# An audio tower with routed experts: routing constants, key products and dummy matmuls moved in the set-up

### Which function is being tuned?

```python
h = einsum(patches(x), W) + b                      # 64 sequences, 63 patches of 128 samples, 512 channels
n = layernorm(h)
Q, K, V = (n @ w for each of 3 heads)
h = h + mean_over_heads(softmax(Q K^T / sqrt(512)) V) @ fc_w.T + fc_b
xf = layernorm(h)
scores = softmax(xf @ gate_w); sel = top_k(scores + expert_bias, 2)
out = silu(xf @ sw1) * (xf @ sw3) @ sw2            # shared expert
out[token] += expert(sel)(xf[token] * score)       # 8 routed experts, silu(. w1) * (. w3) @ w2
return h + out
```

### Which lines change?

The routing constants are made by GpSimd in tile 0, behind that tile's first power, no longer in tile -1; VectorE waits for them in tile 3, no longer before tile 0. The three key products come one behind the other; the bias product stands behind the last of them, where TensorE waits for ScalarE's copies; the three folds all stand in tile -1, the first where the second was, the second with the third. Four dummy products are issued behind the mean and two behind the covariance.

```diff
@@ -21,7 +21,7 @@
 PAD_SEQ = 64
 DIM, HEADS, HID, EXPERTS, TOPK = 512, 3, 448, 8, 2
 P, LOG_P = 128, 7
-WARM_START, WARM_ROUTED = 6, 88
+WARM_START, WARM_MEAN, WARM_SQUARES, WARM_ROUTED = 6, 4, 2, 88
 TOKENS = BATCH * PAD_SEQ
 TILES = TOKENS // P
 KT = DIM // P
@@ -268,7 +268,7 @@
         s_dv = sem("s_dv")
         s_mean, s_cen, s_sps = sem("s_mean"), sem("s_cen"), sem("s_sps")
         s_ssb, s_wa, s_wae, s_gf, s_gfe = (sem(n) for n in ("s_ssb", "s_wa", "s_wae", "s_gf", "s_gfe"))
-        s_f128, s_folded = sem("s_f128"), sem("s_folded")
+        s_bias_ps, s_f128, s_folded, s_g00 = (sem(n) for n in ("s_bias_ps", "s_f128", "s_folded", "s_g00"))
 
         names = ("t_xta t_patch t_y0ps t_y0 t_vare t_var2 t_tanh t_ptlo t_ylo t_xlo t_hlo t_pt t_ptsb "
                  "t_sps t_ups t_var t_rstd t_diag t_usb t_csb t_rps t_rbc t_scps t_s1 t_mx t_nmx "
@@ -518,13 +518,13 @@
                                             out_offset=bass.IndirectOffsetOnAxis(ap=where[n][:, t, k:k + 1], axis=0),
                                             in_=entry[n][:, t, k, :], in_offset=None).then_inc(s_list[k], 16)
 
-            def token_tile(i, attend, ffn, more=True, listing=None, then=None):
+            def token_tile(i, attend, ffn, more=True, constants=False, listing=None, then=None):
 
                 a, f = i + 1, i
                 if attend:
                     pool.wait_ge(T["t_vare"], a + 1)
                     nc.gpsimd.tensor_tensor(rstd[:], varsum[:], neg_half[:], ALU.pow).then_inc(T["t_rstd"], 1)
-                if not ffn:
+                if constants:
                     routing_constants()
                 if listing is not None:
                     list_out(*listing)
@@ -547,8 +547,8 @@
 
             pool.wait_ge(s_patch, 16)
             nc.gpsimd.tensor_copy(patches[:, 0:PATCH], next_patches).then_inc(T["t_patch"], 1)
-            def group(g, listed, before):
-                token_tile(g * GROUP, True, True, listing=(g - 2, 0, (3, 4)) if before else None,
+            def group(g, listed, before, start=False):
+                token_tile(g * GROUP, True, True, constants=start, listing=(g - 2, 0, (3, 4)) if before else None,
                            then=(g - 2, 0, (5,)) if before else None)
                 token_tile(g * GROUP + 1, True, True, listing=(g - 2, 0, (6, 7)) if before else None)
                 token_tile(g * GROUP + 2, True, True)
@@ -556,7 +556,7 @@
                            then=(g - 1, 0, (2,)) if listed else None)
 
             token_tile(-1, True, False)
-            group(0, False, False)
+            group(0, False, False, start=True)
             group(1, True, False)
             with pool.Fori(2, LOOPED) as g:
                 group(g, True, True)
@@ -678,13 +678,13 @@
 
             patches_out(0)
             G_out(2)
+            act_e.wait_ge(s_bias_ps, 1)
+            A(tail_raw[0:HEADS, :], bank[3][0:HEADS, :], ACT.Copy, scale=1.0 / HEADS).then_inc(s_folded, 1)
             act_e.wait_ge(s_f128, 1)
-            A(g00_bc[:], bank[4][:, 0:HEADS], ACT.Copy)
-            A(tail_raw[0:HEADS, :], bank[3][0:HEADS, :], ACT.Copy, scale=1.0 / HEADS).then_inc(s_folded, 1)
+            A(g00_bc[:], bank[4][:, 0:HEADS], ACT.Copy).then_inc(s_g00, 1)
             act_e.wait_ge(s_folded, 1)
             act_e.wait_ge(s_const, 1)
             A(tail_hl[0:TAIL, 0, :], tail_raw, ACT.Copy).then_inc(w_hi, 1)
-            F_hi(0)
 
             def exponentials(b, tiles=GROUP):
                 act_e.wait_ge(r_ez, b + 1)
@@ -704,7 +704,7 @@
                         ins = A(U[:, h, :], bank[1][:, h * P:(h + 1) * P], ACT.Identity, bias=g_col[:, h:h + 1])
                     ins.then_inc(T["t_usb"], 1)
                     if not ffn:
-                        F_hi(1)
+                        F_hi(0)
                 if ffn:
                     act_e.wait_ge(T["t_xn"], f + 1)
                     act_e.wait_ge(T["t_acc"], f)
@@ -722,6 +722,7 @@
                                 accum_out=esum[:, h:h + 1])
                     ins.then_inc(T["t_exp"], 1)
                     if not ffn:
+                        F_hi(1)
                         F_hi(2)
                 if ffn:
                     act_e.wait_ge(T["t_h1ps"], f + 1)
@@ -975,7 +976,7 @@
                     dve.wait_ge(T["t_patch"], a + 1)
                     dve.wait_ge(T["t_sps"], a + 1)
                     if not ffn:
-                        dve.wait_ge(s_folded, 1)
+                        dve.wait_ge(s_g00, 1)
                     V.tensor_tensor(c_sb[:], bank[0][:, P + A1:P + A1 + HEADS], g00_bc[:], ALU.add).then_inc(T["t_csb"], 1)
                     step("t_var", a, V.tensor_tensor_reduce(out=dots[:], in0=bank[0][:, P:P + A1], in1=patches[:],
                                                             scale=1.0, scalar=0.0, op0=ALU.mult, op1=ALU.add,
@@ -983,7 +984,6 @@
                     V.tensor_scalar(varsum[:], varsum[:], s00e[:, 0:1], None, ALU.add).then_inc(T["t_vare"], 1)
                 if not ffn:
                     tail_lo()
-                    F_lo(0)
                 if before:
                     add_stream(i - 1, first)
                 if attend:
@@ -1014,7 +1014,7 @@
                     dve.wait_ge(T["t_rm"], a + 1)
                     V.tensor_scalar(nmx[:], mx[:], rscale[:, 0:1], -1.0, ALU.mult, ALU.mult).then_inc(T["t_nmx"], 1)
                     if not ffn:
-                        F_lo(1)
+                        F_lo(0)
                 if in_hole is not None:
                     in_hole()
                 if attend:
@@ -1027,6 +1027,7 @@
                                               winv[q].unsqueeze(2).broadcast_to([PAD_SEQ, HEADS, SEQ]), ALU.mult)
                     ins.then_inc(T["t_mixw"], 1)
                     if not ffn:
+                        F_lo(1)
                         F_lo(2)
                 if ffn:
 
@@ -1091,11 +1092,13 @@
                 token_tile(g * GROUP + 2, True, True, u=2,
                            in_hole=(lambda: route_places(g - 1, 0)) if chosen else None,
                            in_gap=(lambda: route_entries(g - 1, 0)) if chosen else None)
-                token_tile(g * GROUP + 3, True, True, u=3,
-                           in_gap=lambda: route_shift(g, g * GROUP + GROUP - 1))
+                def shift():
+                    if start:
+                        dve.wait_ge(s_const, 2)
+                    route_shift(g, g * GROUP + GROUP - 1)
+                token_tile(g * GROUP + 3, True, True, u=3, in_gap=shift)
 
             token_tile(-1, True, False, before=False)
-            dve.wait_ge(s_const, 2)
             group(0, False, start=True)
             with dve.Fori(1, LOOPED) as g:
                 group(g, True)
@@ -1244,18 +1247,23 @@
 
 
             pe.wait_ge(s_ones, 1)
-            for n in range(WARM_START):
-                MM(bank[7][:, 0:P], ones[:], ones[:], start=True, stop=True)
+            def keep_busy(times):
+                for n in range(times):
+                    MM(bank[7][:, 0:P], ones[:], ones[:], start=True, stop=True)
+
+            keep_busy(WARM_START)
             pe.wait_ge(s_tok, 32)
             for k in range(KT):
                 ins = MM(bank[0][:, 0:A1], ones[:], A_T[:, k, :], start=k == 0, stop=k == KT - 1)
             ins.then_inc(s_mean, 1)
+            keep_busy(WARM_MEAN)
             pe.wait_ge(s_cen, 1)
             for k in range(KT):
                 MM(bank[1][:, 0:A1], A_T[:, k, 0:P], A_T[:, k, :], start=k == 0, stop=k == KT - 1)
             for k in range(KT):
                 ins = MM(bank[2][:, 0:1], ones[:], bc2[:, k:k + 1], start=k == 0, stop=k == KT - 1)
             ins.then_inc(s_sps, 1)
+            keep_busy(WARM_SQUARES)
             pe.wait_ge(s_ssb, 1)
             for n in range(3 * HEADS * KT):
                 m, db = n // KT, n % KT
@@ -1354,7 +1362,7 @@
                         ins = MM(bank[1][:, h * P:(h + 1) * P], GT[:, h, :], PT[:], start=True, stop=True)
                     ins.then_inc(T["t_ups"], 1)
                     if not ffn:
-                        product_F(1)
+                        product_F(0)
 
                 def scores():
                     if attend:
@@ -1390,6 +1398,7 @@
                         rank_products(LOOPED + 4, to=1)
                 else:
                     scores()
+                    product_F(1)
                     product_F(2)
                 if attend:
                     if not ffn:
@@ -1427,15 +1436,15 @@
                                   lambda: pe.wait_ge(T["t_hlo"], f + 1)).then_inc(T["t_ops"], 1)
 
             product_G(0)
-            for k in range(KT):
-                MM(bank[3][0:HEADS, :], qkvA[:, 2 * HEADS:3 * HEADS, k, P], fcT_sb[:, k, :],
-                   start=k == 0, stop=k == KT - 1)
             product_G(1)
             pe.wait_ge(s_gfe, 1)
             pe.wait_ge(s_const, 1)
             transpose_patches(0)
-            product_F(0)
             product_G(2)
+            for k in range(KT):
```

(3 more changed lines are left out.)

### Where does the old version spend its time?

The page is one execution under the profiler, slowest core; times in us unless marked ns, Lnnn a source line. Parts: engine busy times, 40 slices in busy tenths (PEclk is TensorE's granted clock), DMA queues, the critical chain, the costliest instruction groups (busy, mean ns, idle before and its releaser), DMA issues.

```text
span 1179.7 us, 22267 instructions
## 1 busy us (share of the span) xinstructions
PE 1142.8 (97%) x6551; PEld 986.9 (84%) x6552; DVE 596.9 (51%) x1649; ACT 357.3 (30%) x886; POOL 444.7 (38%) x604
## 2 busy tenths in 40 slices
PE   9989999999999999998899999999999999999985
PEld 8858888888888887887788888888888888888874
DVE  0346777777777777777333333333333333333322
ACT  1234444444444444443112121221212122121211
POOL 3123334444444445454233334333333433333321
PEclk9989999999999999998899999999999999999988
DMA  9415555555578874553593333333883333333493
GB/s 337 185 38 187 189 188 188 187 187 187 187 253 310 312 245 170 175 180 130 198 334 65 63 62 62 62 64 64 251 253 62 62 62 63 64 63 68 100 342 65
DMA packets 73914, 184.77 MB, mean 157 GB/s; under 512 B 10140, under 2 KB 31160, under 8 KB 69654
## 3 DMA queue, kind: packets, MB, share of 16 engines
q1 hardware_dynamic: 55574, 146.08, 35.5%
q0 software_dynamic: 18304, 38.24, 17.4%
HBM read 101.62 MB, written 82.64 MB: 156 GB/s over the span
## 4 chain that ended last, share of the span: by engine, by line
PE 86%; DMA 4%; DVE 4%; issue 2%; POOL 1%; SPq 1%; ACT 1%; DVEq 0%; POOLq 0%; ACTq 0%
PE bank L1293 16%; PE bank L1294 15%; PE bank L1297 14%; PE bank L1311 11%; PE bank L1315 6%; PE bank L1303 3%; PE bank L1267 3%; PE bank L1477 2%; DMA slots<-cutting 2%; PE bank L1316 2%; PE bank L1354 2%; PE bank L1312 2%; PE bank L1348 1%; PE bank L1403 1%; DMA ring<-expert_parts 1%
## 5 line engine op out<-in xcount | busy, mean ns | idle before, releaser
L1293 PE MATMUL bank<-ring,xnT_hl 128*128 x560 | 212.2, 379 | 7.5 <-DMA ring<-expert_parts 5.4
L1294 PE MATMUL bank<-ring,xnT_hl 128*128 x560 | 205.0, 366 | 0.0
L1206 DVE TENSOR_TENSOR hT_hl<-bank,hT_hl 128x512 fp32r<-128x512 f32 x70 | 48.4, 692 | 198.7 <-ACT hT_hl L784 198.7
L784 ACT ACTIVATE hT_hl<-bank 128x512 fp32r<-128x512 f32 x70 | 42.0, 600 | 346.4 <-PE bank L1304 346.4
L536 POOL TENSOR_TENSOR blk_hl<-cutting,blk_hl 128x1408 fp32r<-128x1408 f32 x31 | 99.6, 3212 | 114.0 <-ACT blk_hl L734 106.8
L1297 PE MATMUL bank<-ring,xnT_hl 128*128 x560 | 136.0, 365 | 0.0
L1293 PEld LDWEIGHTS bank<-ring,xnT_hl 128*128 128x128 f32 x560 | 106.5, 190 | 17.6 <-issue 8.4
L1311 PE MATMUL bank<-ring,hT_hl 128*128 x420 | 115.0, 409 | 0.9 <-ACT hT_hl L784 0.9
L1294 PEld LDWEIGHTS bank<-ring,xnT_hl 128*128 128x128 f32 x560 | 106.5, 190 | 8.8
L1297 PEld LDWEIGHTS bank<-ring,xnT_hl 128*128 128x128 f32 x560 | 106.1, 189 | 7.1
L1293 PE MATMUL bank<-shared,xnT_hl 128*128 128x456 f32 (+1 forms) x256 | 102.3, 399 | 0.5 <-ACT xnT_hl L699 0.5
(11 more groups left out here) (256 smaller groups left out, 2296.0 us busy)
## 6 DMA issues: line engine op xcount, KB each, us to landing
expert_parts<-blk_hl SPq DMA_DIRECT2D x32, 1408.0 KB, 5.8
ring<-expert_parts SPq DMA_DIRECT2D x64, 448.0 KB, 8.7
cutting<-in_wpack SPq DMA_DIRECT2D x32, 704.0 KB, 7.6
ring<-expert_parts SPq DMA_DIRECT2D x24, 512.0 KB, 11.0
xn_rows<-xn SPq DMA_DIRECT2D x32, 256.0 KB, 5.3
rows_out<-acc SPq DMA_DIRECT2D x32, 256.0 KB
fold<-in_WqT SPq DMA_DIRECT2D x3, 1024.0 KB, 8.7
fold<-in_WkT SPq DMA_DIRECT2D x3, 1024.0 KB, 17.9
```

What stands on the lines that cost most here:

```text
L784: A(rhT_hl[:, 0], bank[3][:].rearrange("p (k t) -> p k t", k=KT), ACT.Copy).then_inc(R["e_htsb"], 1)
L1206: V.tensor_tensor(rhT_hl[:, 1], bank[3][:].rearrange("p (k t) -> p k t", k=KT), part(rhT_hl, 0), ALU.subtract).then_inc(R["e_hlo"], 1)
L1293: MM(dst, x[0], w[0], start=start and n == 0, stop=False)
L1294: MM(dst, x[0], w[1], start=False, stop=False)
```

### What were the times without the change?

| what | value |
|---|---|
| the profiled execution's own time | 1181.48 us |
| its span in the profile | 1179.7 us |
| TensorE busy | 1142.8 us (97%) |
| TensorE idle before the covariance products (L1255), before the weight products (L1267) | 1.4 us, 0.4 us |
| granted TensorE clock, 12 to 47 us, 47 to 62, 62 to 72 | 1.00, 0.99, 0.84 |
| granted TensorE clock, 72 to 82 us, 82 to 92, 92 to 102 | 0.85, 0.81, 1.00 |
| GpSimd on the routing constants (L474 to L507) | 72.09 to 79.98 us |
| weight split on GpSimd in the first tile (L536) starts | 91.41 us, after 8.68 us idle |

### What was expected?

TensorE was taken as the engine on the chain in the set-up and first token tile, and nearly full in later tiles. Gains 2.3 + 0.5 + 0.8 + 0.9 = 4.5 us gave 1173.9 us; range 1169.5 to 1178.0.

### Did it help?

Run time stayed within half a per cent, down by 0.45%.

The kernel with the change takes 1173.01 us (median of 16 runs, 1170.85 to 1176.3) against 1177.78 us before (16 runs, 1174.3 to 1181.86): a ratio of 0.9955, 95% interval 0.9943 to 0.9968, so 4.8 us are gained.

A forecast was written before the change was run, and what follows sets the result against it.

The forecast's parts named there:

- The constants, forecast at 2.3 us: Before the first normalised tile: without GpSimd's routing constants the power follows the variance, so TensorE's transposes start 2.3 us earlier.
- The constants fall off the chain in tile 0: Tile 0: the constants, about 7.9 us behind the next tile's first power, end near 88 us, before the weight split.
- The order, forecast at 0.5 us: Set-up, last key product to row product: 0.49 us of TensorE idle time goes, now under the bias product.
- the risk that key products in a row bring the clock down: Strongest way to slower, with full dummy cost and constants delaying tile 0: clock drops into the folds; about 1182 us, slower 0.04.
- The dummies, forecast at 0.8 us: Set-up waits of 1.38 and 0.43 us: up to 1.2 us lost, about 2 us back if the clock rises earlier.
- the reading that the mean and covariance products run at half pace: Set-up: 8 records take 2.10 us against 288 in 35.27 us at nearly the same width.
- The shorter hole spares low clock, forecast at 0.9 us: After TensorE's idle time before the first normalised transposes: part of the 0.81 clock spared, at most 1.9 us, counted 0.9.

### Why was the prediction right, and where a step of it was not?

The forecast was a gain of 4.5 us, to 1173.9 us from the 1178.38 of three runs; measured were 4.8 us, 1173.01 against 1177.78. The main cause is the move of the routing constants off GpSimd's path to the first normalisation, 2.3 us on the chain; the dummies come second. Of the four terms two held, that of the dummies was mis-sized on a wrong reading, and that of the low clock behind the hole isn't borne out.

**The constants, forecast at 2.3 us: right, and the largest part.** GpSimd had made them ahead of the power that the first normalised tile waits for, though the variance was ready. Eight kernels were measured, with every combination of the change's three parts (constants, product order, dummies). In all four that make the constants in tile 0, TensorE reaches the transposes of the first normalised tile 7.31 to 7.39 us behind the last fold; in all four that make them earlier, 9.67 to 9.71. That is 2.33 us on the chain, with no overlap between the two groups. The times agree: as ratios to the kernel before, 0.9974 with the move and 0.9995 without it on the mean of four kernels each, 2.5 us with about 1 us of uncertainty. With the constants put back alone, all else as in the change, the kernel took 1176.07 us, a ratio of 0.9992 in place of 0.9955.

**The constants fall off the chain in tile 0: right, with little slack.** They were expected to end near 88 us, about 8.7 us behind the first normalised transposes, and before the split of the routing weights can start. In the kernel with the change they end at 83.82 us, 8.9 us behind those transposes, and the split starts at 84.37. With constants and order but no dummies the slack was gone: ScalarE's copy, for which the split waits, was done at 86.15 us, the constants ended at 87.46 and the split started only at 87.42 (the two spans touch). There the granted clock stayed at 1.00 through tile 0, so the tile reached its split sooner; at 14.67 us it was still the shortest of the eight. Tile 0 did not get longer elsewhere either: 15.90 to 16.09 us with the constants in it, 15.94 to 16.63 without.

The Trainium skill, in "GPSIMD Engine Reference", section 1 Specifications, has GpSimd's memory interfaces shared with VectorE, with contention for some of VectorE's instructions. The traces show little of it: under the constants VectorE's three score operations took 0.67 us, as before, and the scaling of the maxima grew from 0.23 to 0.31. With constants and order alone, where VectorE's weighting of the scores (two inputs) met GpSimd's one product, it took 0.83 us against 0.72 before, and GpSimd's product 0.59 against 0.40.

**The order, forecast at 0.5 us: the size is right in the trace, and not resolved in the time.** The forecast took out an idle time of 0.49 us before the row product. At full pace, the stretch from the weight products to the last fold takes 22.90 us in the new order and 23.48 in the old: 0.58 us. The forecast named the risk that key products in a row bring the clock down. Without dummies that happened in both kernels with the new order (26.1 us, granted clock 0.50), with dummies in neither (22.90). But the clock also fell to the low level with the old order in two of its four profiles (25.2 us), one with dummies and one without, so the fall isn't the order's alone. What decides it stays open. In time the order is worth 0.6 us on the mean, with about 1 us of uncertainty.

**The dummies, forecast at 0.8 us: mis-sized, by a wrong mechanism.** The step that failed is the reading that the mean and covariance products run at half pace, so that dummies cost up to 1.2 us and may bring the clock up earlier, for about 2 us. That held for the one execution profiled. In the three other kernels without dummies the covariance products already ran at full pace (1.16 us). What these kernels lost came later: behind the wait of 1.39 us before the covariance products, the granted clock fell to 0.50 at about 9.3, 9.0 and 8.7 us, during the one-column products that follow them and ahead of the second wait (0.45 us, before the weight products). It stayed there into the weight products, whose 288 records took 33.8 to 35.3 us. In the four kernels with dummies the weight products ran at full pace throughout: 32.5 to 32.7 us without the waits for a matrix, 2.2 us less on the mean. The six dummies took 1.75 to 2.25 us, not 3.0, and nearly all of it inside the waits. So what the runs show in place of the 0.8 us is a clock that was kept up, in four kernels of four, at next to no cost. Whether the four dummies behind the mean do this alone, since the fall came ahead of the second wait, was not tried.

The size is less sure. By the times the dummies are worth 1.8 us on the mean of four kernels against four, with about 1 us of uncertainty. The weight products end at 43.42 us on the mean with dummies and 45.11 without, 1.7 us earlier, but the single ends overlap (42.32 to 44.67 against 43.59 to 46.80). Of these 1.7 us, 0.7 lie in earlier starts, part of which comes from mean products that ran faster ahead of the dummies (1.18 and 1.46 us in two of the four kernels, 1.73 to 2.09 elsewhere), and so from chance. The end of the last fold is 3.3 us earlier on the mean with dummies (66.42 to 67.57 us against 67.08 to 71.96), because the new order kept its pace only with them; that dummies near 9 us do this 40 us later isn't shown.

The Trainium skill, in "TensorE: Matmul & The Clock Gate", section "What's actually happening", puts it so that "the default state is throttled, and activity releases the throttle", and gives two states, 1.2 and 2.4 GHz. The traces agree: the first 12 records took 2.93 us in all eight kernels, 0.24 us each, where the dummies, of the same size, took 1.06 us for 8 in the kernel with the change. Stretches stand at 0.50 or 1.00, and at values between only where they can hold a transition.

**Why the gain of the dummies is not larger.** The third query matrix takes part of it back. With all three parts TensorE was ready for it at about 16.5 us and waited 2.88 us, until 19.39; with order and dummies it waited 1.84 us, until 18.48; with constants and dummies 0.34, until 17.66; with dummies alone it passed at about 17.2 without a wait. Of the 2.2 us that the weight products save, these waits take 1.3 on the mean. The transfers are issued from 1.85 us in all of them, so the landing itself moved by some 2 us, and most of the 2.88 us belongs to that one execution; why it moved stays open.

**The shorter hole spares low clock, forecast at 0.9 us: not shown.** Tile 0 took 15.69 us on the mean with the shorter hole and 16.24 without. One kernel (14.67) makes most of the difference, the only one of the eight whose granted clock stayed at 1.00 there; the other three lie at 15.90 to 16.09, against 15.94 to 16.63. In these three a hole of 1.60 us, behind one of 0.53, still brought the clock to 0.50.

So the terms read 2.3, 0.6, about 1.8 and 0 to 0.6 in place of 2.3, 0.5, 0.8 and 0.9. The sum came out right in part by luck, as two errors cancel: the clock was saved, but behind the set-up's first wait and hardly behind the hole.

### What carries over to other kernels?

Look at what an engine does just before the operation that the others wait for: work with a late deadline, such as constants, belongs behind it, and its last user should carry the wait. Fill a wait of TensorE with dummies where the next long stretch of products would otherwise start at the low clock, but see first what that stretch waits for next, since a transfer can take the lead back (here 1.3 of 2.2 us). One profile is one execution: where the clock rises or falls in it is not a property of the kernel until several profiles show it.

### What was not expected of the hardware?

The granted clock of a stretch can read full while the products are slow. The busy time by stretch of the kernel before:

```profile
12.00:14.00 2.00, 2.00 (x11) 2.00 (x11) 0.00 (x0) 0.28 (x1) 0.00 (x0) 1.00 1.04 413
14.00:16.00 2.00, 2.00 (x11) 2.00 (x10) 0.00 (x0) 0.28 (x1) 0.00 (x0) 1.00 1.04 413
16.00:18.00 2.00, 2.00 (x13) 2.00 (x13) 0.00 (x0) 0.28 (x1) 0.00 (x0) 1.00 1.03 402
18.00:20.00 2.00, 2.00 (x20) 2.00 (x20) 0.00 (x0) 0.56 (x2) 0.00 (x0) 1.00 1.05 400
```

Each line has its stretch in us, its length, the busy time and records of PE, PEld, DVE, ACT and POOL, then the granted clock, the DMA share and GB/s. Eleven records in 2 us are the pace that the kernel with only the new product order shows at a granted clock of 0.50 (12 to 14 us); here they stand beside 1.00, up to the rise of the pace near 17 us. Where a trace has not yet shown a change of level, the pace of a known product is the better witness. Also, with the same code up to there, the four kernels without dummies ended their weight products anywhere from 43.59 to 46.80 us, by where the clock rose and fell.
